# Closing and projection pieces in portions of two tiles, in the four gaps of an attention step

## The diff under test

A step gets a list of pieces for each of its four gaps, behind each of its four units, in place of one list at its end. The residual sum, the statistics, the aggregation and the normalisation become pieces of their own, of two tiles each where they work on tiles; the subtraction on VectorE behind a query/key projection (`qk_difference`) becomes a piece of its own one gap after the projection. Which gap each stands in is counted from the chain's start (step 7 or 3, third gap).

```diff
--- before.py
+++ after.py
@@ -136,12 +136,10 @@
             between["load"]()
 
             pieces = between_schedule(between)
-            pieces[10, 8] = [lambda: clear_slots(nc, inner, block, m, sem)]
+            pieces[10, 8, PER - 1] = [lambda: clear_slots(nc, inner, block, m, sem)]
             for g in range(PASSES):
                 for h in range(len(attention_steps(is_causal(g)))):
-                    attended["step"](g, h)
-                    for piece in pieces.get((g, h), ()):
-                        piece()
+                    attended["step"](g, h, [pieces.get((g, h, k), ()) for k in range(PER)])
             attended["last"]()
         with ExitStack() as inner, nc.Block() as block:
             w = load_experts(nc, inner, m, t, sem)
@@ -363,20 +361,39 @@
             nc.gpsimd.tensor_tensor(rstd[n][:, tiles, 1:2], rstd[n][:, tiles, 0:1], power[:],
                                     ALU.pow).then_inc(rstd_done[n], 1)
 
-    def statistics(dve, n, x, g):
-        for i in range(G * g, G * g + G):
-            nc.vector.bn_stats(stats[n][:, i, :], x[:, i, :]).then_inc(stats_done[n], 1)
-        for i in range(G * g, G * g + G):
-
-            dve.wait_ge(stats_done[n], i + 1)
-            nc.vector.bn_aggr(mean_var[n][:, i, :], stats[n][:, i, :]).then_inc(mv_done[n], 1)
-
-    def normalise(dve, n, x, to, g):
-
-        dve.wait_ge(rstd_done[n], g + 1)
-        for i in range(G * g, G * g + G):
-            nc.vector.tensor_scalar(to[:, i, :], x[:, i, :], mean_var[n][:, i, 0:1], rstd[n][:, i, 1:2],
-                                    ALU.subtract, ALU.mult).then_inc(normed[n], 1)
+    def statistics(n, g, i):
+
+        @block.vector
+        def _(dve):
+            x = total if n == "outer" else m["x1"]
+            if n == "outer":
+                dve.wait_ge(*ring["read"](product[g]))
+            else:
+                dve.wait_ge(normed["outer"], G * g + i + 2)
+            for tile in range(G * g + i, G * g + i + 2):
+                nc.vector.bn_stats(stats[n][:, tile, :], x[:, tile, :]).then_inc(stats_done[n], 1)
+
+    def aggregate(n, g):
+
+        @block.vector
+        def _(dve):
+            for i in range(G * g, G * g + G):
+
+                dve.wait_ge(stats_done[n], i + 1)
+                nc.vector.bn_aggr(mean_var[n][:, i, :], stats[n][:, i, :]).then_inc(mv_done[n], 1)
+
+        scale(n, g)
+
+    def normalise(n, g, i):
+
+        @block.vector
+        def _(dve):
+            x, to = (total, m["x1"]) if n == "outer" else (m["x1"], hat)
+
+            dve.wait_ge(rstd_done[n], g + 1)
+            for tile in range(G * g + i, G * g + i + 2):
+                nc.vector.tensor_scalar(to[:, tile, :], x[:, tile, :], mean_var[n][:, tile, 0:1],
+                                        rstd[n][:, tile, 1:2], ALU.subtract, ALU.mult).then_inc(normed[n], 1)
 
     def multiply(g):
 
@@ -402,28 +419,6 @@
             nc.vector.tensor_tensor(total[:, tiles, :], ring["bank"](e).rearrange("p (k d) -> p k d", k=G),
                                     m["x"][:, tiles, :], ALU.add).then_inc(*ring["release"](e))
 
-            dve.wait_ge(*ring["read"](e))
-            statistics(dve, "outer", total, g)
-
-        scale("outer", g)
-
-    def norm_outer(g):
-
-        @block.vector
-        def _(dve):
-            normalise(dve, "outer", total, m["x1"], g)
-
-            dve.wait_ge(normed["outer"], G * g + G)
-            statistics(dve, "inner", m["x1"], g)
-
-        scale("inner", g)
-
-    def norm_inner(g):
-
-        @block.vector
-        def _(dve):
-            normalise(dve, "inner", m["x1"], hat, g)
-
     def turn_hat(g):
 
         e = hat_turned[g] = ring["take"]()
@@ -468,6 +463,11 @@
             act.wait_ge(ring["ready"], e + 1)
             nc.scalar.activation(parts[:, which, 0, CH * c:CH * c + CH], ring["bank"](e), ACT.Copy).then_inc(part1, 1)
 
+    def qk_difference(n):
+
+        g, which = divmod(n, 2)
+        c = g % NCH
+
         @block.vector
         def _(dve):
 
@@ -476,8 +476,8 @@
                 dve.wait_ge(projected["part3"], projected["items"])
             else:
                 dve.wait_ge(part3, n - 1)
-            nc.vector.tensor_tensor(rest[:, n % 2, :], ring["bank"](e), parts[:, which, 0, CH * c:CH * c + CH],
-                                    ALU.subtract).then_inc(*ring["release"](e))
+            nc.vector.tensor_tensor(rest[:, n % 2, :], ring["bank"](made[n]), parts[:, which, 0, CH * c:CH * c + CH],
+                                    ALU.subtract).then_inc(*ring["release"](made[n]))
 
     def qk_rest(n):
 
@@ -535,27 +535,45 @@
             sp.dma_start(to, parts[:, which, p, :]).then_inc(stored, 16)
 
     return dict(load=load, store=store, stored=stored, turn_attention=turn_attention, multiply=multiply,
-                norm_outer=norm_outer, norm_inner=norm_inner, turn_hat=turn_hat, qk=qk, qk_rest=qk_rest, v=v)
+                statistics=statistics, aggregate=aggregate, normalise=normalise, turn_hat=turn_hat, qk=qk,
+                qk_difference=qk_difference, qk_rest=qk_rest, v=v)
 
 
 def between_schedule(work):
 
 
     pieces = {}
-    order = [(g, h) for g in range(PASSES) for h in range(len(attention_steps(is_causal(g))))]
-
-    def put(start, after, name, n):
-        at = order[order.index(start) + after]
-        pieces.setdefault(at, []).append(lambda: work[name](n))
+    gaps = [(g, h, k) for g in range(PASSES) for h in range(len(attention_steps(is_causal(g)))) for k in range(PER)]
 
     for b in range(B):
         last = GROUPS * (b + 1) - 1
-        for c, start in enumerate(((last, 7), (last + 1, 3))):
+        for c, start in enumerate(((last, 7, 2), (last + 1, 3, 2))):
             g = NCH * b + c
-            for after, name, n in ((0, "turn_attention", g), (1, "multiply", g), (3, "norm_outer", g),
-                                   (5, "norm_inner", g), (6, "turn_hat", g), (7, "qk", 2 * g), (8, "v", g),
-                                   (8, "qk_rest", 2 * g), (9, "qk", 2 * g + 1), (10, "qk_rest", 2 * g + 1)):
-                put(start, after, name, n)
+            start = gaps.index(start)
+
+            def put(after, name, *what):
+                pieces.setdefault(gaps[start + after], []).append(lambda: work[name](*what))
+
+            put(0, "turn_attention", g)
+            put(4, "multiply", g)
+            put(5, "statistics", "outer", g, 0)
+            put(6, "statistics", "outer", g, 2)
+            put(7, "aggregate", "outer", g)
+            put(12, "normalise", "outer", g, 0)
+            put(13, "normalise", "outer", g, 2)
+            put(14, "statistics", "inner", g, 0)
+            put(15, "statistics", "inner", g, 2)
+            put(16, "aggregate", "inner", g)
+            put(21, "normalise", "inner", g, 0)
+            put(22, "normalise", "inner", g, 2)
+            put(24, "turn_hat", g)
+            put(28, "qk", 2 * g)
+            put(29, "qk_difference", 2 * g)
+            put(31, "qk_rest", 2 * g)
+            put(32, "v", g)
+            put(36, "qk", 2 * g + 1)
+            put(37, "qk_difference", 2 * g + 1)
+            put(39, "qk_rest", 2 * g + 1)
     return pieces
 
 
@@ -1067,7 +1085,7 @@
 
     pass_of = [g for g in range(PASSES) for _ in steps[g]]
 
-    def step(g, h):
+    def step(g, h, pieces):
         s = base[g] + h
 
         def ahead(k):
@@ -1075,14 +1093,22 @@
             if n < len(all_units):
                 unit(n)
 
+        def between(k):
+            for piece in pieces[k]:
+                piece()
+
         ahead(0)
+        between(0)
         scores(s, 0)
         ahead(1)
+        between(1)
         scores(s, 1)
         ahead(2)
+        between(2)
         if s > 0:
             values(s - 1)
         ahead(3)
+        between(3)
         if h == TURN_1 and g > 0:
             turn_outputs(g - 1, NCH - 1)
         if h == turn_0(g):
```

## The computation

```python
# cut to what matters; _layernorm without weights, ln1/ln2 with weights and biases
x = L0_attn_query                                   # (2, 1024, 128), 16 heads of 8
q, k, v = x@wq + x@Aq@Bq*4, x@wk, x@wv + x@Av@Bv*4
q, k = apply_rope(q), apply_rope(k)
x = _layernorm(x + softmax(causal(q@k.T / sqrt(8))) @ v @ wo)       # "outer" norm -> x1
h = _layernorm(x) * ln1_w + ln1_b                                   # "inner" norm -> hat
q, k, v = split(h @ w_qkv)
y = x + softmax(q@k.T / sqrt(8)) @ v @ w_proj
y = y + moe_mlp(_layernorm(y) * ln2_w + ln2_b)      # one of 8 experts per token
out = _layernorm(x + y)
```

## Where the time went without the edit

| | |
|---|---|
| median of 3 runs | 835.63 us (835.62 to 836.09) |
| profiled execution | 836.05 us, span 834.2 us |
| TensorE matmuls busy | 733.6 us (88%) |
| VectorE busy | 645.1 us (77%) |
| ScalarE busy | 471.1 us (56%) |
| mean granted TensorE clock | 0.938 |

### One profiled run, no edit

The page is one execution under the profiler, slowest core; times in us unless marked ns, Lnnn a source line. Parts: engine busy times, 40 slices in busy tenths (PEclk is TensorE's granted clock), DMA queues, the critical chain, the costliest instruction groups (busy, mean ns, idle before and its releaser), DMA issues. The chain is left out here.

```text
span 834.2 us, 27306 instructions
## 1 busy us (share of the span) xinstructions
PE 733.6 (88%) x11870; PEld 369.9 (44%) x11871; DVE 645.1 (77%) x1363; ACT 471.1 (56%) x588; POOL 191.0 (23%) x337
## 2 busy tenths in 40 slices
PE   3819799999999999988999999999999999750995
PEld 2412355555545555433344444444444442440984
DVE  3839488888877889998899999999999990350564
ACT  1310266566555665656777777777777779510542
POOL 8221112112222121113211110011111111155586
PEclk9965699999999999999999999999999999955998
DMA  5242202112010420210022242020100000333220
GB/s 117 75 126 66 59 14 61 29 36 62 17 46 8 130 55 11 60 48 13 2 60 78 57 149 50 13 46 16 36 26 3 3 3 1 99 117 113 68 84 23
DMA packets 29493, 43.35 MB, mean 52 GB/s; under 512 B 6775, under 2 KB 22280, under 8 KB 28224
## 3 DMA queue, kind: packets, MB, share of 16 engines
q1 hardware_dynamic: 27168, 37.21, 16.4%
q0 software_dynamic: 1600, 3.36, 1.2%
q10 hardware_dynamic: 608, 1.07, 0.6%
HBM read 28.74 MB, written 12.93 MB: 50 GB/s over the span
## 5 line engine op out<-in xcount | busy, mean ns | idle before, releaser
L881 DVE TENSOR_REDUCE a_maxima<-mx 128x1 f32<-128x512 f32 (+3 forms) x896 | 513.1, 626 | 62.2 <-PE mx L871 38.1
L1036 ACT ACTIVATE a_probs<-st 128x1024 f32<-128x1024 f32 x448 | 395.5, 932 | 221.2 <-PE st L1023 110.4
L868 PE MATMUL mx<-ks,qs 96*32 96x512 bf16 (+3 forms) x3584 | 320.4, 372 | 35.5 <-DMA ks<-parts_k 16.8
L1023 PE MATMUL st<-qs,ks 128*32 128x512 bf16 (+3 forms) x3584 | 259.9, 359 | 1.2 <-ACT a_probs L1036 0.8
L1056 PE MATMUL po<-a_probs,vst 128*32 128x512 f32 (+3 forms) x1792 | 212.3, 549 | 0.6 <-ACT a_probs L1036 0.6
L868 PEld LDWEIGHTS mx<-ks,qs 96*32 96x32 bf16 x3584 | 96.9, 97 | 215.9 <-DVE a_maxima L881 100.2
L1023 PEld LDWEIGHTS st<-qs,ks 128*32 128x32 bf16 x3584 | 94.4, 97 | 71.1 <-ACT a_probs L1036 13.5
L841 POOL TENSOR_TENSOR a_mparts<-a_mrows,a_zeros 16x128 bf16<-16x128 f32 x32 | 14.3, 447 | 431.2 <-DVEq L921 431.2
L1056 PEld LDWEIGHTS po<-a_probs,vst 128*32 128x32 f32 x1792 | 53.4, 111 | 38.2 <-ACT a_probs L1036 1.5
L871 PE MATMUL mx<-mask_qk,identb 128*32 128x128 bf16 x1024 | 61.9, 239 | 0.0
L1026 PE MATMUL st<-mask_kq,identb 128*32 128x128 bf16 x1024 | 53.7, 222 | 0.0
(11 more groups left out here) (172 smaller groups left out, 524.1 us busy)
## 6 DMA issues: line engine op xcount, KB each, us to landing
qs<-parts_q SPq DMA_DIRECT2D x48, 192.0 KB
ks<-parts_k SPq DMA_DIRECT2D x48, 192.0 KB
w<-in_L_ffn_w SPq DMA_DIRECT2D x8, 512.0 KB, 7.7
slots<-no_token SPq DMA_DIRECT2D x1, 2955.5 KB, 12.4
moe_taken<-slots SPq DMA_DIRECT2D x23, 128.5 KB, 2.0
parts_q<-a_probs SPq DMA_DIRECT2D x6, 256.0 KB, 4.5
parts_k<-a_probs SPq DMA_DIRECT2D x6, 256.0 KB, 4.5
qs<-a_mparts SPq DMA_DIRECT2D x96, 4.0 KB, 1.8
```

Of the source, the lines that this page charges most:

```text
L868: mm = nc.tensor.matmul(bank(e)[c:c + VW, 0:w], qs[0:MROW, slot, qb // QPC, j, q:q + VW], ks[0:MROW, slot, j, ck * CH:ck * CH + w], start= ...
L881: nc.vector.tensor_reduce(maxima[:, slot, qb // QPC, QPC * j + qb % QPC, ck:ck + 1], bank(e)[:, 0:w], X, ALU.max).then_inc(*release(e))
L1023: mm = nc.tensor.matmul(st[pair][c:c + VW, jj, 0:w], ks[:, slot, j, kb * P + c:kb * P + c + VW], qs[:, slot, qc, j, q0:CH], start=True, st ...
L1036: nc.scalar.activation(probs[:, (2 * s + pair) % PROBS, :, 0:w], st[pair][:, :, 0:w], ACT.Exp).then_inc(exp_done, 1)
```

## Expected

TensorE was taken to set the pace, tied to VectorE by three PSUM banks. A little under half of its 9 to 11 us of gaps, about 4.4 us, was taken off 835.6 us: 831.2 us, range 828.0 to 835.5.

## Measured

Change in run time: +0.64%.

The changed kernel takes 841.45 us (median of 4 runs, 840.78 to 842.28) against 835.86 us for the kernel before: a ratio of 1.0064, 95% interval 1.0046 to 1.0081. It is slower by 5.6 us.

What follows compares the result with a forecast made beforehand.

Steps and rivals of the forecast that it cites:

- TensorE sets the pace, and its gaps move the end: While the pieces run, TensorE has gaps of about 9 us, perhaps 11; every microsecond of them moves the end.
- A unit between copy and subtraction hides VectorE's wait of 1 us: Behind query/key projections, a unit of maxima before the subtraction hides most of VectorE's 1 us waits (4.0 us in two chains).
- the two things that make TensorE's gaps: Whole pieces holding VectorE longer than the three-bank ring covers, and VectorE's waits for the copy before a projection's subtraction.
- Cutting VectorE's 2.3 us of normalisation, statistics and aggregation into portions saves part of TensorE's waits: In the chains' pieces, five portions replace 2.3 us of VectorE work; the ring absorbs part of the deficit, not all.
- The way to be slower that was named: Transposes two units behind the last normalisation stop TensorE 0.7 us in four chains each: 838.4 us; slower by over 0.2%: 0.12.

## Afterwards

### Why the prediction was wrong

The forecast was 831.2 us, a gain of 4.4 us; the changed kernel took 841.45 us against 835.86, a loss of 5.6.

**The main cause.** The change puts one unit of maxima between the copy of a query/key projection and the subtraction that frees the projection's PSUM bank. The unit's scores in turn stand behind TensorE's multiplication by the values. TensorE then runs out of banks behind each of the eight projections, as only three take turns: it waited 7.3 us for these subtractions, 1.2 us before. With the subtraction alone put back ahead of the unit these waits fell to 0.2 us and the time to 835.30 us, which is 0.9988 of the kernel before (0.9977 to 0.9999): without these waits the loss is gone.

**TensorE sets the pace, and its gaps move the end.** This step held. From before the first piece to behind the last the time grew by 5.2 us, TensorE's idle time by 5.6 us, its busy time not at all (211.78 and 211.43 us).

**A unit between copy and subtraction hides VectorE's wait of 1 us.** This is the step that failed. The prediction took VectorE's wait of 1 us for the copy as one of the two things that make TensorE's gaps, and its sum had no term for a bank that is held longer. VectorE's wait for the copy did vanish (8.3 us in 8 waits in all four chains, none after), but it had cost TensorE little, 1.2 us of its 12.2 us idle: while it lasted TensorE went on into the other two banks. The bank held longer cost about 6 us (841.45 against 835.30 us with the subtraction put back). With the subtraction put back the wait is there again, 7.6 us in 8 waits, in a kernel that is 6 us faster than the changed one. The wait belonged to an engine with time to spare at that moment; what mattered was when the bank came free. In one projection followed through, it came free 0.7 us after the end of the copy in the kernel before and 1.85 us after it in the changed one, since the scores of the unit in between were started only 0.12 us after the copy had ended, and VectorE had to reduce them first.

The Trainium skill's page "Perfetto Trace Analysis", section "Optimizing Tensor Performance", advises to rotate independent matmul groups through PSUM banks so that the evacuation of one overlaps the matmuls of the next. The traces agree, and here the order of the evacuations decided whether they overlap: with the same three banks TensorE waited 1.2 us (kernel before) and 0.2 us (subtraction put back) for this evacuation with the subtraction right behind the copy, and 7.3 us with a unit's reduction ahead of it.

**Cutting VectorE's 2.3 us of normalisation, statistics and aggregation into portions saves part of TensorE's waits.** The traces bear the mechanism out. The score matmuls' waits for the maxima fell from 8.8 to 3.7 us, and where the uncut block had been followed by a wait of 1.20 us, the cut one reads (the same stretch of work in the changed kernel):

```profile
392.60 0.60 DVE L395 TENSOR_SCALAR x<-x,b_mean_var_outer,b_rstd_outer 128x128 f32<-128x128 f32 x2
...
393.11 0.68 DVE L899 TENSOR_REDUCE a_maxima<-mx 128x1 f32<-128x512 f32 x1
393.71 0.48 DVE L374 BATCH_NORM_STATS2 b_stats_inner<-x 128x6 f32<-128x128 f32 x2
...
394.10 0.68 DVE L899 TENSOR_REDUCE a_maxima<-mx 128x1 f32<-128x512 f32 x1
...
394.83 0.40 PE L886 MATMUL mx<-ks,qs 96*32 96x512 bf16 x4 [0.58 <-DVE a_maxima L899]
```

A unit (0.68 us) goes between two portions, and TensorE's wait is 0.58 us. The size was too hopeful. With both new waits undone (the subtraction put back and the transposes two gaps later) the waits for the maxima are 5.6 us, not 3.7, and the kernel takes 833.73 us, 0.9970 of the kernel before (0.9959 to 0.9980): a gain of about 2.5 us where 4.4 were forecast. That the cutting brings all of it is not shown: the pieces also stand in another gap than before, and in the trace of the kernel before TensorE's granted clock fell for a while (0.65 from 222 to 226 us), in this one it stayed at 1.00 while the pieces ran. In the changed kernel the gain was lost under the rest.

**The way to be slower that was named.** The transposes of the normalised tiles, two units behind the last normalisation instead of four, were said to stop TensorE for 0.7 us in each chain. They did, for about 1 us each:

```profile
400.03 0.60 DVE L395 TENSOR_SCALAR x<-x,b_mean_var_inner,b_rstd_inner 128x128 f32<-128x128 f32 x2
...
400.69 0.66 PE L432 MATMUL mx<-ident,x 128*128 128x128 f32 x4 [1.01 <-DVE x L395]
```

TensorE stands 1.01 us until the second portion has ended, 3.9 us in the four chains. But this is the smaller part: with the transposes moved two gaps on, and nothing else, the time was still 840.27 us, 1.2 us less, as 0.9 us of waits for a bank took their place and the units' waits for the maxima rose by 1.8 us. The named way was real and was not the main one; the main one, the subtraction behind a unit, stood among the gains.

### What to carry to other kernels

When a ring of buffers joins two engines, ask of each reorder when the buffer comes free, and only then whether an engine waits: a wait of the emptying engine is harmless as long as the filling one still has free buffers. Nothing that itself waits for the filling engine should be put ahead of an evacuation, and whatever else takes a buffer in between brings the moment nearer at which none is left. When a block is cut into portions, check each consumer's distance, in units, to the last portion.

### What the runs showed of the hardware

TensorE's granted clock fell to half (1.2 of 2.4 GHz) for one spell while the pieces ran in two traces, those of the kernel before and of the one with the subtraction alone put back (0.70 from 358 to 362 us); the other four show 1.00 there throughout. In the kernel before TensorE stood for 1.55 us until 220.09; four matmuls of L1023 (128x512) took 0.40 us at 221.01 and 0.68 us at 221.99. From the granted clock (0.93 from 218 to 222 us, 0.65 from 222 to 226) some 1.7 us of full clock were lost there, an estimate. A long wait did not always bring this: after 1.95 us of standing until 362.04 in the same trace, and after 1.39 us until 386.19 in the changed kernel, the clock stayed at 1.00.

TensorE's busy time is a weaker reading than its idle time: with every piece one gap later it was 209.78 us from before the first piece to behind the last, for the same 4,038 matmul records that took 211.43 us in the changed kernel, at a granted clock of 1.00 in both. The cause was not found, so a difference of that size in busy time is not used as evidence here; idle time and the length of that stretch are.
